# Fused attention and gated recurrence on eight cores: the order of the front, quarter products behind row maxima, a third score bank

## The chip, the cores and the metric

One Trainium2 chip, all 8 cores. Each core works on 2 of the 16 batch entries, with no exchange between cores. The time is device microseconds of the slowest core.

## The reference

Two layers, each added to its input; T = 256 rows, E = 256 features, 16 heads of 16.

```python
query = seq2 + b_self
k = (concat([seq1 + b_prev, seq2 + b_self]) @ Wk + bk)   # per head
v = (concat([seq1, seq2]) @ Wv + bv)
score_prev = q . k[:, :l1] * SCALE ; score_self = (q * k[:, l1:]).sum(-1) * SCALE
weights = softmax(concat([masked(score_prev), score_self]))
x = x + (weights[:-1] @ v[:l1] + weights[-1] * v[l1:]) @ Wo + bo
ctx = causal_ema(x, tau_ctx)
gated = x * sigmoid([x, ctx] @ Wg.T + bg)
traces = ema of gated * mod for 16 time constants, blended by softmax(blend)
out = (gelu(x @ Wsoma.T + bsoma) * sigmoid(temporal @ Wtemp.T + btemp)) @ Wout.T
x = x + layernorm(out) * gamma + beta
```

## The kernel before, in words

Everything is written by hand in raw engine programs: the order of each engine's instructions is the order of the source, and engines meet at semaphores. PSUM has eight banks in four pairs, m, s, o and x; a list `uses` gives each stage its bank and the signal that frees it.

**Front.** The loads come on SP's queue: `cols`, `wq`, `x2t[0]`, `wk`, `xt[0]`, `x2t[1]`, `xt[1]`, `wv`, then small constants. A product of the front is the sum of three fp32r products of 256 columns, because each operand is split in a top part (VectorE `cut`, L898, then a ScalarE copy `cut_copy`, L703) and a rest (`rest`, L903 on VectorE, L1282 on GpSimd for `wk` and `wv`). `split_product` (L390) makes 12 matmuls for one of the ten products q, k, ks, vs, vp of two entries: query, key, key of the second sequence, value of the second and of the first. The bias that a shift of the input makes (`b_self @ Wq` and its like) is a product by itself (`bias_product`, L372, 4 written matmuls of 1 or 2 columns each time), with matmuls of constants (`keep_warm`, L411) around it.

**Splitting q and k.** ScalarE writes q and k in full (`projection`, L708), then a bf16 high part (L714); VectorE takes the residue (`middle`, L912), ScalarE its bf16 middle part, VectorE the low part (`lower`, L917). DMAs (`stack_parts`, L302) put the six pairs of parts on 96 partitions for each head, so that one bf16 matmul with 97 rows gives a score. SP issues them in the order of the list, k's high part of entry 0 goes by GpSimd.

**Maxima and scores.** For each of 32 heads `max_scores` (L446, two matmuls) fills an m bank, and VectorE reduces it (`maximum`, L941). Eight heads' maxima make a negative row in three bf16 parts (`top_parts`, on VectorE, in four stages), which TensorE transposes (`top_rows`, L455), ScalarE copies (L739), and SP puts in the stack. `scores` (L466) makes the transposed scores less the maximum in one of two s banks, ScalarE takes the exponential (`weights`, L753), and `values` (L479, 16 matmuls of 32 columns' weight) multiplies four heads at a time. TensorE's order: 16 maxima of entry 0 with a constant matmul or a stage behind each; then maximum h+1 of entry 1 and scores h of entry 0; then scores of entry 1 with the later stages of entry 0 between them (`between`).

**Behind it** come the projection, the recurrence as products with decay matrices (`near`, `far`), the gates and the layer norm of both entries, interleaved. The change leaves that part in place.

## Time and profile before

| | |
|---|---|
| median of 3 runs | 126.13 us (124.94 to 126.97) |
| the profiled execution | 125.37 us |
| its span, slowest core (core 3) | 123.6 us |
| spans of the 8 cores | 121.6 to 123.6 us |
| busy: PE, DVE, ACT, POOL | 106.6, 82.8, 52.6, 40.1 us |

The profiled execution's 125.37 us is its span and 1.77 us outside it. All stretches and rows are of that execution, on core 3 unless a row says otherwise.

### The profile page before, as it was taken

The numbers are of one execution on the slowest core, as the hardware profiler recorded it, in microseconds if no ns is written. First come the engines' busy times: TensorE is split into PE (matmuls) and PEld (weight loads), VectorE is DVE, ScalarE is ACT, GpSimd is POOL, SyncE is SP. The second block draws the span as 40 slices with busy tenths as digits, with TensorE's granted clock in tenths as the row PEclk, the third lists the DMA queues.
The fourth block names the chain that finished last, engine by engine and source line by source line (L and its number), as shares of the span: only waits on it lengthen the run. The fifth ranks groups of instructions, "written<-read, shape, count | busy, mean of one in ns | idle before, by whom it ended". The sixth has DMA issues, their size and how long they took to land.

```text
span 123.6 us, 1987 instructions; the slowest of 8 cores (121.6 to 123.6 us)
## 1 busy us (share of the span) xinstructions
PE 106.6 (86%) x701; PEld 76.9 (62%) x701; DVE 82.8 (67%) x186; ACT 52.6 (43%) x106; POOL 40.1 (32%) x57
## 2 busy tenths in 40 slices
PE   5899999996867979996899898797999999899830
PEld 1469999983622435452675465576779988798410
DVE  2389937519799897986685992156997266709671
ACT  4144686692651047784767541637311212020200
POOL 6427406000341003000039920008364828541120
PEclk9999999999995599999999999999999999999997
DMA  3894037877785000000000000000000000000202
GB/s 59 192 325 103 15 92 227 257 213 211 185 290 191 4 5 0 7 0 4 5 4 0 0 5 0 0 0 0 0 0 5 3 3 0 0 0 0 85 0 85
DMA packets 6905, 7.95 MB, mean 64 GB/s; under 512 B 1486, under 2 KB 4880, under 8 KB 6896
## 3 DMA queue, kind: packets, MB, share of 16 engines
q1 hardware_dynamic: 6688, 7.44, 21.1%
q0 software_dynamic: 208, 0.40, 1.2%
q8 instruction: 5, 0.08, 0.3%
q14 instruction: 4, 0.03, 0.1%
HBM read 4.03 MB, written 0.52 MB: 37 GB/s over the span
## 4 chain that ended last, share of the span: by engine, by line
PE 59%; DVE 15%; issue 10%; POOL 5%; DMA 3%; ACT 3%; POOLq 1%; DVEq 0%; SPq 0%; ACTq 0%
PE x_bank L390 8%; PE o_bank L479 7%; PE o_bank L372 6%; DVE row_max L941 6%; PE x_bank L372 6%; PE m_bank L446 5%; PE s_bank L466 5%; POOL qk_room L1325 4%; DMA soma_room<-in_wq 3%; PE m_bank L523 3%; PE m_bank L390 2%; PE s_bank L390 2%; PE o_bank L411 2%; DVE qf L1001 2%; PE m_bank L372 2%
## 5 line engine op out<-in xcount | busy, mean ns | idle before, releaser
L753 ACT ACTIVATE probs<-s_bank 128x512 f32<-128x512 f32 x32 | 18.4, 597 | 16.7 <-PE s_bank L466 16.4
L941 DVE TENSOR_REDUCE row_max<-m_bank 128x2 f32<-128x512 f32 x32 | 21.2, 688 | 6.2 <-PE m_bank L446 6.1
L446 PE MATMUL m_bank<-k_stack,q_stack 97*128 97x256 bf16 x64 | 14.1, 307 | 4.1 <-DVE row_max L941 3.5
L446 PEld LDWEIGHTS m_bank<-k_stack,q_stack 97*128 97x128 bf16 x64 | 4.7, 103 | 12.9 <-DVE row_max L941 10.6
L466 PE MATMUL s_bank<-q_stack,k_stack 100*128 100x256 bf16 x64 | 11.7, 274 | 0.9 <-ACT probs L753 0.7
L479 PE MATMUL o_bank<-probs,v_ones 128*32 128x256 f32 x128 | 8.6, 385 | 1.6 <-ACT probs L753 1.6
L1316 POOL TENSOR_TENSOR state_in<-far_in,mod_n 128x512 f32<-128x512 f32 (+1 forms) x4 | 4.6, 1168 | 12.0 <-DVE mod_n L1015 12.0
L466 PEld LDWEIGHTS s_bank<-q_stack,k_stack 100*128 100x128 bf16 x64 | 5.4, 99 | 4.6 <-ACT probs L753 2.9
L1325 POOL TENSOR_TENSOR qk_room<-qk_room 128x448 f32<-128x448 f32 (+2 forms) x6 | 5.9, 978 | 7.1 <-DVE qk_room L1044 7.0
L411 PE MATMUL o_bank<-warm 128*128 128x512 bf16 x18 | 6.9, 545 | 1.4 <-DVE warm L1104 1.4
L1325 POOL TENSOR_TENSOR qk_room<-qk_room,v_self 128x384 f32<-128x384 f32 (+3 forms) x8 | 5.9, 743 | 2.6 <-DVE v_self L1044 1.4
L479 PEld LDWEIGHTS o_bank<-probs,v_ones 128*32 128x32 f32 x128 | 3.3, 109 | 4.8 <-ACT probs L753 2.8
L411 PE MATMUL s_bank<-warm 128*128 128x512 bf16 x13 | 6.3, 485 | 0.0
L1334 POOL TENSOR_SCALAR soma_room<-blend,pow_col 128x256 f32<-128x256 f32 x2 | 1.1, 554 | 15.7 <-DVE blend L1176 15.7
L1306 POOL TENSOR_TENSOR self_pv<-v_self,self_p 128x512 f32<-128x512 f32 x2 | 2.5, 1242 | 9.4 <-issue 9.4
L1295 POOL TENSOR_TENSOR far_in<-consts,sp 128x768 f32<-128x768 f32 x1 | 1.5, 1491 | 12.0 <-DVE sp L1148 12.0
L411 PEld LDWEIGHTS o_bank<-warm 128*128 128x128 bf16 x18 | 2.2, 134 | 4.3 <-issue 2.2
L1001 DVE TENSOR_TENSOR_SCAN qf<-sp_u,x1t 128x256 f32<-128x256 f32 x4 | 4.7, 1210 | 0.0
L1329 POOL TENSOR_TENSOR rstd<-var_eps,minus_half 128x2 f32<-128x2 f32 x2 | 1.4, 706 | 8.7 <-DVE var_eps L1086 8.7
L1026 DVE SCALAR_TENSOR_TENSOR kf<-qf,x1t 128x512 f32<-128x512 f32 x2 | 1.6, 824 | 3.8 <-ACT qf L800 3.8
L703 ACT ACTIVATE x_top<-x_bits 128x512 fp32r<-128x512 f32 x4 | 2.5, 630 | 3.3 <-DVE x_bits L898 3.3
L975 DVE TENSOR_TENSOR den<-s_bank,self_p 128x16 f32<-128x16 f32 x2 | 0.3, 170 | 4.9 <-PE s_bank L488 4.9
(297 smaller groups left out, 282.0 us busy)
## 6 DMA issues: line engine op xcount, KB each, us to landing
q_stack<-qk_room SPq DMA_DIRECT2D x12, 128.0 KB, 2.9
k_stack<-qk_room SPq DMA_DIRECT2D x9, 128.0 KB, 2.4
x2t<-in_x2t SPq DMA_DIRECT2D x2, 256.0 KB, 5.5
xt<-in_xt SPq DMA_DIRECT2D x2, 256.0 KB, 6.1
wg<-in_wg SPq DMA_DIRECT2D x1, 512.0 KB
out<-result SPq DMA_DIRECT2D x2, 256.0 KB, 2.0
k_stack<-qk_room POOLq DMA_DIRECT2D x3, 128.0 KB, 3.3
soma_room<-in_wq SPq DMA_DIRECT2D x1, 256.0 KB, 3.9
```

Of the source, the lines that this page charges most:

```text
L372: ins = mm(dst, lhs(k), rhs(k), start=(k == (kbs[0] if first is None else first)), stop=(k == (kbs[-1] if last_of is None else last_of)))
L390: last = mm(dst[:, E * n:E * n + E], x[:, k, blk(n)], y[:, k, :], start=(k == 0 and i == 0), stop=(k == NB - 1 and i == 2))
L411: mm(dst[:, :], warm[:, 0:P], warm[:, :], start=True, stop=True)
L446: last = mm(dst[:, T * t:T * t + T], q_stack[b][rows, slot(h), blk(t)], k_stack[b][rows, slot(h), :], start=True, stop=True)
L466: last = mm(dst[:, T * k:T * k + T], k_stack[b][rows, slot(h), blk(k)], q_stack[b][rows, slot(h), :], start=True, stop=True)
L479: last = mm(dst[32 * j:32 * j + 32, T * (g % 2):T * (g % 2) + T], v_ones[b][:, k, h, :], probs[:, h % 8, k, :], start=(k == 0), stop=(k == ...
L523: last = mm(dst[:, T * e:T * e + T], wg[:, k, blk(e)], x1t[b][:, k, :] if k < NB else ctx_t[:, k - NB, :], start=(k == 0), stop=(k == 2 * ...
L753: fn(probs[:, h % 8, :, :], halves(bank_of[f"a{h}", b]), ACT.Exp).then_inc(probs_ready.sem, 1)
L941: v.reduce_max(row_max[b][:, :, h], halves(bank_of[f"m{h}", b]), AX.X).then_inc(max_ready.sem, 1)
L1001: last = v.tensor_tensor_scan(ctx_t[:, c, :], sp_u[:, 0:1].to_broadcast([P, T]), x1t[b][:, c, :], 0.0, ALU.mult, ALU.add)
L1316: last = g.tensor_tensor(state_in[:, lo:hi, :], far_in[:, lo:hi, :], mod_n[:, k, :].unsqueeze(1).to_broadcast([P, hi - lo, D]), ALU.mult)
L1325: g.tensor_tensor(rows, rows, near_p[n % len(near_p)][:, :, 0:CH - n], ALU.add).then_inc(near_added.sem, 1)
```

## The change

1. **Biases.** `bias_product` is gone. The host appends the shift as two columns to each transposed input (`TX = T + 2`), so loads, cuts and copies have 516 elements a partition instead of 512, and the products of entry 0 have 258 columns; column 256 of the bank is the bias (`bias_of`).
2. **q and k.** They are made block by block (`by_block`), each block of entry 0 in its own bank. ScalarE writes the high part straight from PSUM (`high`), VectorE takes the residue from PSUM (`middle`); kf is written no more, and qf later (`whole_q`). `SCALE` moves into the exponential.
3. **GpSimd** makes the rest of `wq`, the low parts of entry 1, the mask rows' DMAs and the scaling of `far_out` and `pow_col`.
4. **Small work** (softplus, halved biases, blend softmax) goes ahead of the maxima.
5. **TensorE's order.** 14 constant matmuls open the program; q, k and ks of entry 0 and q and k of entry 1 come first, and ks of entry 1 and all four value products follow in quarters of three matmuls behind maxima (`after_max`). There are no constant matmuls between maxima. Scores start at step 14 of one loop over 32 maxima (`LAG`), `values` goes in halves of 8 matmuls, and scores 9 to 17 rotate over three banks.
6. **DMAs.** ScalarE issues the transposed maximum's DMA itself; five late weights are loaded before the stacks of entry 1, the other four after the first maximum row has landed.

```diff
-            split_product("vs", pe_vs, 0, x2_parts[0], wv_parts)
-            split_product("vp", pe_vp, 0, x_parts[0], wv_parts)
...
+            after_max = {**quarters(0, ks_of, 1), **quarters(4, vs_of, 0), **quarters(8, vp_of, 0),
+                         **quarters(12, vs_of, 1), **quarters(18, vp_of, 1)}
...
+            for n in range(B * H + LAG):
+                if n >= LAG:
+                    s = n - LAG
+                    scores(s // H, s % H)
+                if n < B * H:
+                    max_scores(n // H, n % H)
...
+                    if n in after_max:
+                        product_of, b, ns, ks = after_max[n]
+                        product_of(b, ns, ks)
+                    if n == 9:
+                        top_rows(0, 0)
+                    if n == 12:
+                        self_of(1)
+                if n >= LAG:
+                    if s >= 5 and s % 4 in (1, 2):
+                        values((s // 4 - 1) // 4, (s // 4 - 1) % 4, s % 4 - 1)
...
+            def bias_of(bias, name, made, source, e):
+
+                wait(dve, made, 0, e + 1)
+                v.tensor_tensor(bias[:, e:e + 1], bank_of[f"{name}{e}", 0][:, T:T + 1],
+                                cols[:, COLS[source] + e:COLS[source] + e + 1], ALU.add).then_inc(biases_made, 1)
...
-                v.tensor_tensor(res[ALL], whole[b][ALL], part[b][0], ALU.subtract).then_inc(res_made.sem, 1)
+                for e in es:
+                    wait(dve, high, b, e + 1 if b == 0 else NB)
+                    v.scalar_tensor_tensor(res[:, e, :], block_of(name, b, e), bias[:, e:e + 1], part[b][0][:, e, :],
+                                           ALU.add, ALU.subtract).then_inc(res_made.sem, 1)
...
+            rest(wq_parts[1], wq, wq_bits, wq_cut, wq_rested)
+            constant_rows(pool, 1)
             rest(wk_parts[1], wk, wk_bits, wk_cut, wk_rested)
```

TensorE, among the maxima of entry 0, before, from head 4 on (`m_bank` a maximum's scores, `warm` the constant operand, `self_prod` the self scores of entry 1):

```order
L446 MATMUL m_bank0<-k_stack0,q_stack0 128x256 x2
L411 MATMUL s_bank1<-warm 128x512
L446 MATMUL m_bank1<-k_stack0,q_stack0 128x256 x2
L430 MATMUL x_bank1<-head_of,self_prod 128x8 x4
L446 MATMUL m_bank0<-k_stack0,q_stack0 128x256 x2
```

The same place now:

```order
L474 MATMUL m_bank0<-k_stack0,q_stack0 128x256 x2
L390 MATMUL x_bank0<-wv_rest,x2_top0 128x256
L390 MATMUL x_bank0<-wv_top,x2_rest0 128x256
L390 MATMUL x_bank0<-wv_top,x2_top0 128x256
L474 MATMUL m_bank1<-k_stack0,q_stack0 128x256 x2
```

A quarter of a value product stands where a constant matmul stood, and the maximum behind it waits in its queue for it.

TensorE, where maxima of entry 1 and scores of entry 0 alternate, before:

```order
L466 MATMUL s_bank1<-q_stack0,k_stack0 128x256 x2
L479 MATMUL o_bank0<-probs,v_ones0 32x256 x8
L446 MATMUL m_bank1<-k_stack1,q_stack1 128x256 x2
L466 MATMUL s_bank0<-q_stack0,k_stack0 128x256 x2
L446 MATMUL m_bank0<-k_stack1,q_stack1 128x256 x2
```

The same place now:

```order
L474 MATMUL m_bank1<-k_stack1,q_stack1 128x256 x2
L507 MATMUL o_bank0<-probs,v_ones0 32x256 x4
L494 MATMUL s_bank1<-q_stack0,k_stack0 128x256 x2
L474 MATMUL m_bank0<-k_stack1,q_stack1 128x256 x2
L507 MATMUL o_bank0<-probs,v_ones0 32x256 x4
L494 MATMUL x_bank1<-q_stack0,k_stack0 128x256 x2
```

A group of `values` stands in two halves with a score and a maximum between them, and a score may go to `x_bank1`.

VectorE, ahead of its first maximum (`row_max`), before (`self_pv` and `attn` hold residues, `qk_room` the parts):

```order
L935 SCALAR_TENSOR_TENSOR self_prod<-s_bank0,bias_ks,qf0 128x256 [waits q_ready,pe_ks]
L935 SCALAR_TENSOR_TENSOR self_prod<-s_bank0,bias_ks,qf0 128x256
L912 TENSOR_TENSOR self_pv<-qf1,qk_room1 128x512 [waits q_mid,q_high]
L917 TENSOR_TENSOR qk_room1<-self_pv,qk_room1 128x512 [waits q_mid]
L912 TENSOR_TENSOR attn<-kf1,qk_room1 128x512 [waits k_mid,k_high]
L941 TENSOR_REDUCE row_max0<-m_bank0 128x2 [waits pe_max]
```

The same place now, up to the instruction ahead of the first maximum:

```order
L1194 TENSOR_TENSOR blend_t<-blend_t,blend_m 128x32 [waits set_dve]
L973 TENSOR_TENSOR bias_ks<-o_bank0,cols 128x1 [waits q_ready,pe_ks,set_dve]
L973 TENSOR_TENSOR bias_ks<-o_bank1,cols 128x1
L977 SCALAR_TENSOR_TENSOR self_prod<-o_bank0,bias_ks,qf0 128x256 [waits biases_made]
L977 SCALAR_TENSOR_TENSOR self_prod<-o_bank1,bias_ks,qf0 128x256
L946 SCALAR_TENSOR_TENSOR self_pv<-s_bank0,bias_q,qk_room1 128x256 [waits q_high,q_mid]
L946 SCALAR_TENSOR_TENSOR self_pv<-s_bank0,bias_q,qk_room1 128x256 [waits q_high]
L1201 TENSOR_REDUCE blend_s<-blend_t 128x2 [waits set_act]
L1202 RECIPROCAL blend_s<-blend_s 128x2 [waits set_dve]
L1203 TENSOR_SCALAR blend_s<-blend_s 128x2 [waits set_dve]
L1204 TENSOR_TENSOR blend_t<-blend_t,blend_s 128x32 [waits set_dve]
L1206 COPY blend_8<-blend_t 128x256 [waits set_dve]
```

The low part of q and the residue of k have left this place, and the blend softmax has come in.

## Rows read from the trace of the kernel before

**Rows 1.** Spans and mean granted TensorE clock of two cores.

```profile
core 2: 121.7 us, clock 0.989
core 3: 123.6 us, clock 0.967
```

**Rows 2.** Busy time by stretch: PE, PEld, DVE, ACT, POOL; PEclk, DMA, GB/s.

```profile
0.00:27.26 27.26, 25.21 (x147) 21.61 (x148) 15.30 (x28) 15.58 (x29) 10.07 (x21) 1.00 0.60 164
27.26:43.84 16.58, 13.12 (x70) 6.63 (x69) 14.79 (x30) 5.04 (x12) 2.99 (x2) 0.79 0.59 172
43.84:78.30 34.46, 30.87 (x278) 17.95 (x275) 25.43 (x65) 20.50 (x41) 9.29 (x14) 1.00 0.01 2
78.30:123.60 45.30, 37.41 (x214) 30.71 (x210) 27.25 (x64) 11.47 (x25) 17.72 (x20) 0.98 0.03 12
```

**Rows 3.** Timeline of VectorE and ScalarE in the front: start, duration, instruction.

```profile
5.17 0.43 DVE L898 TENSOR_SCALAR o_t<-soma_room 128x512 int32<-128x512 int32 x1 [2.46 <-DMA soma_room<-in_wq]
...
8.45 1.49 DVE L898 TENSOR_SCALAR x_bits<-xt 128x512 int32<-128x512 int32 x1 [0.22 <-DMA xt<-in_xt]
...
11.06 0.43 DVE L898 TENSOR_SCALAR x_bits<-x2t 128x512 int32<-128x512 int32 x1
...
19.80 0.69 DVE L917 TENSOR_TENSOR qk_room<-attn,qk_room 128x512 bf16<-128x512 f32 x1 [0.70 <-ACT qk_room L714]
...
19.13 0.63 ACT L714 ACTIVATE qk_room<-attn 128x512 bf16<-128x512 f32 x1 [0.76 <-DVE attn L912]
19.67 0.82 ACT L708 ACTIVATE qf<-m_bank,bias_q 128x256 f32<-128x256 f32 x2
```

**Rows 4.** Timeline of GpSimd in the front.

```profile
8.39 1.27 POOL L1282 TENSOR_TENSOR wk_rest<-mixed,o_t 128x512 fp32r<-128x512 f32 x1 [3.57 <-DVE o_t L898]
...
10.08 1.65 POOL L1287 TENSOR_SCALAR mask_rows<-iota_k,lens 2x256 bf16<-2x256 f32 x1
```

**Rows 5.** The tile k_stack: its DMAs on SP (ns), and landing of all.

```profile
L302 SPq DMA_DIRECT2D k_stack<-qk_room x9: 585/593/1390, 19.9 to 29.5; - x9
...
DMA to landing us min/median/max: 2.3/2.5/4.5
```

**Rows 6.** Timeline of VectorE, from the first maximum on.

```profile
27.26 0.69 DVE L941 TENSOR_REDUCE row_max<-m_bank 128x2 f32<-128x512 f32 x1 [2.50 <-PE m_bank L446]
...
33.16 1.26 DVE L1151 TENSOR_TENSOR blend_t<-blend_t,blend_m 128x32 f32<-128x32 f32 x1
34.45 2.49 DVE L941 TENSOR_REDUCE row_max<-m_bank 128x2 f32<-128x512 f32 x4
```

**Rows 7.** Busy time by stretch, around the fall of TensorE's clock.

```profile
36.50:43.40 6.90, 6.17 (x24) 2.39 (x23) 6.21 (x14) 0.37 (x1) 1.07 (x1) 0.52 0.33 104
33.20:36.60 3.40, 1.78 (x11) 0.62 (x9) 3.37 (x5) 1.96 (x7) 1.69 (x2) 1.00 0.88 270
```

**Rows 8.** The chain that ended last: start, share, what.

```profile
19.05 2.82 PE s_bank L390 x24
...
23.27 0.79 PE o_bank L430 x8
...
42.39 0.43 PE m_bank L446 x2
...
47.18 0.22 PE s_bank L466 x2
...
48.16 1.00 PE o_bank L479 x16
...
60.38 1.09 PE m_bank L488 x8
...
72.94 3.46 PE m_bank L523 x16
```

**Rows 9.** Timeline: the second maximum row's copy, and the score that needs it.

```profile
47.93 0.36 ACT L739 ACTIVATE top_t<-x_bank 24x256 bf16<-24x256 bf16 x1
...
50.56 0.39 PE L466 MATMUL s_bank<-q_stack,k_stack 100*128 100x256 bf16 x2
```

More of the change, by code:

```diff
@@ L109, in build @@
         ident = sb("ident", [P, P])
+        wq_parts, wk_parts, wv_parts = ([sb(f"w{n}_{part}", [P, NB, E], F32R) for part in ("top", "rest")]
+                                        for n in "qkv")
         head_of = sb("head_of", [P, H // NB])
@@ L400, in projected, with natural @@
                 last.then_inc(done.sem, 1)
+            def natural(name, done, b, rows, weights, ts=range(NB), ks=range(NB)):
+                for t in ts:
+                    dst = bank(name, b) if t == 0 and 0 in ks else bank_of[name, b]
+                    split_product(dst[:, E * t:E * t + E], done,
+                                  [lambda k, p=p: p[:, k, blk(t)] for p in rows],
+                                  [lambda k, p=p: p[:, k, :] for p in weights], ks, t == NB - 1)
             def flipped(name, done, b, src):
@@ L411, in keep_warm, with by_block @@
                 mm(dst[:, :], warm[:, 0:P], warm[:, :], start=True, stop=True)
+            def by_block(name, done, b, weights, rows, each_block, es=range(NB), ks=range(NB)):
+                for e in es:
+                    if b == 0:
+                        dst = bank(f"{name}{e}", b)[:, 0:TX]
+                    else:
+                        dst = (bank(name, b) if e == 0 and 0 in ks else bank_of[name, b])[:, T * e:T * e + T]
+                    n = TX if b == 0 else T
+                    split_product(dst, done, [lambda k, p=p: p[:, k, blk(e)] for p in weights],
+                                  [lambda k, p=p: p[:, k, 0:n] for p in rows], ks, each_block or e == NB - 1)
             def q_of(b):
@@ L558, in from_states @@
             def from_states(b):
+                pe.wait_ge(set_pool, POOL_PREPARED)
                 dst = bank("yt", b)
@@ L646, in output_bias @@
                 last.then_inc(set_pe, 1)
-            values(0, 3)
-            between = {1: [lambda: top_rows(1, 1)], 2: [lambda: sums_natural(0)], 3: [blend_rows], 4: [output_bias],
-                       7: [lambda: attended(0)], 9: [lambda: attention_out(0)],
-                       12: [lambda: hidden(0)], 14: [lambda: input_gate(0)]}
-            for h in range(H):
-                scores(1, h)
-                if h >= 5 and h % 4 == 1:
-                    values(1, h // 4 - 1)
-                for stage in between.get(h, ()):
-                    stage()
@@ L658, in _, with quarters @@
-            values(1, 3)
+            pe.wait_ge(set_dve, 1)
+            for _ in range(WARM):
+                keep_warm(o_bank[1])
+            pe.wait_ge(wq_copied, 1)
+            pe.wait_ge(wq_rested, 1)
+            q_of(0)
+            pe.wait_ge(wk_copied, 1)
+            pe.wait_ge(wk_rested, 1)
+            k_of(0)
+            ks_of(0)
+            q_of(1)
+            k_of(1)
+            pe.wait_ge(loaded_ident, 48)
+            self_of(0)
+            def quarters(first, product_of, b):
+                return {first + NB * n + k: (product_of, b, (n,), (k,)) for n in range(NB) for k in range(NB)}
@@ L660, in _ @@
+            for k in range(NB):
+                values(1, 3, k)
             sums_natural(1)
@@ L1293, in _, with lower @@
             pool.wait_ge(loaded_consts, 32)
-            pool.wait_ge(set_dve, DVE_BIAS + 2)
+            pool.wait_ge(set_dve, DVE_SOFT)
+            rest(wv_parts[1], wv, wv_bits, wv_cut, wv_rested)
+            def lower(part, res, mid, low):
+                wait(pool, mid, 1, 1)
+                g.tensor_tensor(part[1][2], res[:, :, :], part[1][1], ALU.subtract).then_inc(low.sem, 1)
+            lower(q_part, q_res, q_mid, q_low)
             step(g.tensor_tensor(far_in[:, :, :], c_far_e, sp[:, 0:D].unsqueeze(1).to_broadcast([P, 6 * CH, D]),
```

495 lines of the change are left out of this document (239 added, 256 removed).

## The prediction

> **What bounds the kernel now.** I read the spans of the cores first, then the stretches, the timelines of the engines, and last the chain. Core 3 ends last, 1.9 us behind core 2, with the lower clock [rows 1]: part of its time is the luck of the clock. I cut its span at three events [rows 2]: the first row maximum at 27.26, the first scores at 43.84, the last value product at 78.30. In the front and between 43.84 and 78.30 TensorE is busy about 90%; between 27.26 and 43.84 VectorE is (14.79 of 16.58 us), and the clock is 0.79 there. The last 45.30 us are the recurrence, whose order the change leaves alone. So three stretches can change: the way to the first maximum, the maxima before any score, and scores, maxima and values together.
>
> **Step 1, up to the first maximum (27.26 before).** TensorE works up to it through nine of the ten split products, and VectorE waited 2.50 us for it [rows 6]. The change takes four products (vs and vp of entry 0, ks and vs of entry 1) out of the way: 48 matmuls at 2.82/24 = 0.12 us [rows 8], 5.6 us. What is late next? I follow the new order.
>
> - VectorE. GpSimd now makes the rest of wq. A VectorE operation that meets one of GpSimd's on whole tiles waits: the cut at 8.45 took 1.49 us where it takes 0.43 [rows 3], because GpSimd had begun at 8.39 [rows 4]; one of 32 elements took 1.26 [rows 6]. wq is cut by 5.6 [rows 3], GpSimd's rest of it ends at 6.9. The cut of x2t[0] then starts at 6.9, its rest ends about 8.05, q starts at 8.1. The cut of xt[0] is held by the rest of wk until about 9.8 again; its rest ends at 10.95, 0.3 later than before.
> - k of entry 0 then runs from 11.0 to 12.4 at full clock or to 13.6 at half. The high part of a block is 0.41 us of ScalarE (0.82 for two), a middle part 0.63 [rows 3]. With two residues of 0.4 between them, and the rest of x2t[1] and q's low part ahead of it, k's low part is ready at 16.0 (half clock: 16.9), where before it started at 19.80 and took 0.69 [rows 3]: 3.5 to 4.5 us earlier.
> - Its DMA is issued by 17.5 to 18.4 at 0.59 each, and lands 2.3 to 4.5 later [rows 5]: at 20 to 23.
> - Meanwhile VectorE has the cut and rest of xt[1], the cut of wv (ends 17.6 to 18.5), and the blend maximum, whose second operation meets GpSimd's rest of wv: held to about 19 to 20. Then biases and self products to 20.4 to 21.3, residue of q for entry 1 (after ScalarE's high part at 21.3) to 22.1, and five small operations of the blend softmax, 1.1 us: the first maximum at 23.3, or 24.2 on a core that was at half clock, or 0.8 more if the softmax's copy meets GpSimd's low part of q.
>
> TensorE has the self scores (0.79 [rows 8]) and the first maxima's scores done by 22. So VectorE is the bound of this stretch, not TensorE. I take 24.0: **minus 3.3 us**. Bounds: 23.2 and 26.2, the last if the stacks land at their slowest and the locks add up.
>
> A rule bears on this. In the rows, VectorE's cut at 11.06 took its 0.43 [rows 3] while GpSimd's mask rows, on 2 partitions, ran from 10.08 for 1.65 us [rows 4]: no wait. The Trainium skill (SBUF — State Buffer, Who interferes with whom) says that whichever of the two starts first has the shared ports for its whole instruction and the other fully blocks, without regard to the number of partitions. By that rule the rest of xt[0] would be held by the mask rows to 11.85, 0.9 later, and the first maximum would be at 24.9. By the row it is not; the sum goes by the row.
>
> **Step 2, first maximum to first scores (16.58 before).** A maximum costs 2.49/4 = 0.62 us [rows 6]. Before, 18 maxima's scores stood in TensorE's queue ahead of the first scores; now 14 do. The softplus and blend work that VectorE had here (the row at 33.16 is one of its operations, 1.26 us held by GpSimd [rows 6]) is gone. And TensorE waited there: in the 3.40 us before 36.60 it was busy 1.78, then its clock fell to half for 6.9 us [rows 7], in which it, not VectorE, set the pace (0.43 for a maximum's scores and as much for a constant matmul [rows 8]). Now: 9 maxima 5.6, residue of k 0.8, self products 0.8 and the eight heads' parts 1.0 make 8.2, so the first row is ready at 32.2; transpose 0.3, copy 0.36, and from the copy's end at 48.29 to the score at 50.56 it was 2.27 us [rows 9], so that the DMA lands at about 35.1. TensorE comes there at about 35.3: 5 more maxima by VectorE, and the self scores of entry 1 in front. The clock: TensorE waits in 18.6 to 23.9 as it did before 36.60, and I count on a fall. At half clock a step is 0.43 for the maximum's scores and 3 x 0.21 = 0.64 for the quarter, 1.07 against 0.62; but VectorE's other work lies in these steps, and TensorE is then never idle. In the trace full clock came back during unbroken work. I take 0.3 to 0.7 us: first scores at 35.6, a stretch of 11.6, **minus 5.0 us**. Bounds: minus 6.5 (no fall) and minus 2 (half clock in all of it: 14 x 1.07 = 15.0).
>
> **Step 3, first scores to the last values (34.46 before).** TensorE's work here, at full clock: 32 scores at 0.22 to 0.23, 7.4; 18 maxima's scores, 4.1 (14 before, 3.2); 8 groups of values at 1.00, 8.0; 6 quarters at 0.35, 2.1 (none before); three transposed rows 0.6; and the seven stages of entry 0 behind the scores, from the sums' 1.09 to the gate's 3.46, 8.9 [rows 8]. Before 28.1, now 31.1. So 6.4 us of the 34.46 were waits: a group of values of 1.00 us holds back the next maximum's scores, VectorE runs dry, then TensorE waits for it. Halves of 0.5 fit in a maximum's 0.62, and a third bank takes ScalarE's 0.60 off the path. What stays: the maximum rows' DMAs, 2.27 us from copy to score, with TensorE there 0.7 and 0.5 us early for two of them by my count; the last exponential, 0.7; and about 0.9 of loose ends. 31.1 + 2.8 = 33.9: **minus 0.6 us**. ScalarE has room: 20.50 of 34.46 busy [rows 2], and four DMA issues of about 0.7 each. Bounds: 31.1 (minus 3.4) and 31.1 + 6.4 = 37.5 (plus 3.0).
>
> **What costs nothing.** The softplus chain goes where VectorE stood idle for 2.46 us until wq landed [rows 3]; without that cover its seven tiny operations would cost 1 to 2 us at the very start. The five late loads move no stack: TensorE needs entry 1's only at the sixteenth maximum. Blend rows and the near weights come earlier, and nobody waited for them. Two more columns are under 1%. If that cover is gone, it is the late loads: `output_bias` waits for all nine, the last four issued after 35; 20 us of cover.
>
> **Step 4, the tail (45.30 before):** nothing, 0 within 0.5.
>
> **Sum.** 3.3 + 5.0 + 0.6 = 8.9: span 114.7, and with the 1.77 us outside it 116.5 against 125.37. The median of the runs was 0.76 above the profiled execution, so **117.2 us**.
>
> **The rivals.**
>
> - *The front does not move* (0.14). GpSimd's locks and the stacks' landing keep the first maximum at 26.7 or later. For it: six more operations of GpSimd beside VectorE's. Against: k's low part is 3.5 us earlier in its chain. Then 0.6 + 5.0 + 0.6: 119.9 us.
> - *The waits of step 3 stay* (0.12). TensorE's fuller queue is the bound and still waits 6.4 us: VectorE's parts, ScalarE's copies and the DMAs give them back. 37.5 instead of 33.9: minus 3.3, minus 5.0, plus 3.0, 120.8 us.
> - *The gain goes elsewhere* (0.04): both of these at once: minus 0.6, minus 5.0, plus 3.0, 123.5 us, and with a little more lost within 2% of before.
> - *Slower* (0.04). There are no constant matmuls between maxima any more, and TensorE waits from 18.6 to 23.9, so its clock falls and stays at half. Price: step 2 at 15.0 is 3.4 more than I count; in the 18 combined steps 14.4 us of work double, 14.4 more; together 17.8 against a gain of 8.9: 135.0 us. It decides from 11.4 us of loss on, all of step 2 and 8 us of step 3. For it: the fall at 36.60 after 1.6 us of waiting. Against: in the 6.9 us at half clock with 6.17 busy [rows 7] the clock came back, and quarters are denser than the constant matmuls were.
>
> **How the numbers follow.** My forecast has 0.66, with its own range 114.5 to 119.5. A measurement of this kernel tells about 2% from no change, 2.5 us. The first case and the first two rivals are faster by more than that: 0.92; within 2% 0.04, slower 0.04. The range of 8 in 10 takes in both rivals on the near side and the bounds of steps 1 to 3 partly at once: 113.0 to 121.5.
>
> **What would show it.** Right: first maximum at 23.3 to 24.9 with VectorE busy before it; first scores at 35 to 36.5; TensorE over 90% busy from there to 68 to 69.5, no 0.3 us gap behind each group of values; the last 45.3 us as before. Wrong: a first maximum that waits for TensorE or a DMA; a clock under 0.7 past 31; gaps at scores 0, 8, 16 and 24 of over 1.5 us; a tail that is longer.

## The result, and the profile after

The changed kernel takes 120.25 us (median of 4 runs, 119.99 to 120.43), the kernel before 125.64 in the same comparison: a ratio of 0.9587, 95% interval 0.9522 to 0.9652. It is faster by 5.4 us, where 8.9 were forecast (117.2 us). The profiled execution took 120.31 us, its span 118.5. Line numbers in rows are those of each run's own kernel. In the table of experiments below, times are medians of all executions of a kernel, while ratios and intervals leave out those in a slower state, in which some cores show a lower granted clock and the time is some per cent longer.

The spans of the cores, slowest and fastest, which answer to [rows 1]:

```profile
core 2: 118.5 us, clock 0.956
...
core 4: 117.0 us, clock 0.985
```

Busy time by stretch on core 2, cut at the same three events as [rows 2] (columns as there; rows of the changed kernel in this section are of core 2, those of the kernel before of core 3):

```profile
0.00:23.45 23.45, 17.11 (x92) 12.48 (x92) 15.19 (x42) 15.79 (x32) 14.86 (x28) 0.91 0.79 181
23.45:35.73 12.28, 10.76 (x70) 9.32 (x70) 10.70 (x24) 3.16 (x7) 4.55 (x5) 0.75 0.68 165
35.73:73.28 37.55, 34.65 (x304) 20.39 (x302) 26.33 (x58) 22.00 (x43) 9.12 (x14) 1.00 0.11 30
73.28:118.50 45.22, 37.37 (x210) 30.77 (x210) 27.61 (x64) 11.46 (x25) 17.72 (x20) 1.00 0.03 12
```

The first maximum comes at 23.45 instead of 27.26, the first scores 12.28 us behind it instead of 16.58 (VectorE is busy for 10.70 us in that stretch, 14.79 before), the tail is 45.2 us as before. But the third stretch grew from 34.5 to 37.5 us. TensorE is busy in it for 34.65 us (30.87 before), at full clock.

The third stretch in two parts, cut where the last maximum's scores start; first the kernel before, then after:

```profile
43.84:56.02 12.18, 11.19 (x109) 5.58 (x106) 10.41 (x27) 8.81 (x18) 1.06 (x1) 1.00 0.01 2
56.02:78.37 22.35, 19.74 (x174) 12.37 (x170) 15.02 (x38) 11.69 (x23) 8.23 (x13) 1.00 0.01 3
```

```profile
35.73:53.05 17.32, 15.47 (x142) 9.14 (x141) 13.44 (x30) 11.44 (x23) 1.06 (x1) 1.00 0.23 63
53.05:73.22 20.17, 19.17 (x163) 11.24 (x162) 12.89 (x29) 10.56 (x21) 8.06 (x13) 1.00 0.01 1
```

TensorE's timeline of that stretch (start, duration, instruction, the wait before it and what ended it). These are all its waits of 0.15 us and more, and one half of a values group at 46.55:

```profile
38.69 0.39 PE L494 MATMUL s_bank<-q_stack,k_stack 100*128 100x256 bf16 x2 [0.28 <-ACT probs L773]
...
40.85 0.39 PE L474 MATMUL m_bank<-k_stack,q_stack 97*128 97x256 bf16 x2 [0.69 <-DVE row_max L983]
...
44.92 0.39 PE L494 MATMUL s_bank<-q_stack,k_stack 100*128 100x256 bf16 x2 [0.30 <-DMA q_stack<-top_t]
...
46.00 0.39 PE L494 MATMUL s_bank<-q_stack,k_stack 100*128 100x256 bf16 x2 [0.47 <-ACT probs L773]
46.23 0.38 PE L474 MATMUL m_bank<-k_stack,q_stack 97*128 97x256 bf16 x2
46.55 0.64 PE L507 MATMUL o_bank<-probs,v_ones 128*32 128x256 f32 x8
47.12 0.39 PE L494 MATMUL s_bank<-q_stack,k_stack 100*128 100x256 bf16 x2
...
55.92 0.39 PE L494 MATMUL s_bank<-q_stack,k_stack 100*128 100x256 bf16 x2 [0.26 <-ACT probs L773]
...
72.15 1.07 PE L507 MATMUL o_bank<-probs,v_ones 128*32 128x256 f32 x16 [0.69 <-ACT probs L773]
```

Each wait is single, and the rows name an exponential, a maximum or a DMA as what ended it; together they are 2.7 us. A half of the values holds TensorE for 0.57 us (46.55 to 47.12), and the matmul pair ahead of it for 0.32 (46.23 to 46.55), where a pair takes 0.23 otherwise. The 0.69 at 40.85 goes back to VectorE, which was held by GpSimd. VectorE and GpSimd at that place, and the same two in the front:

```profile
10.46 0.70 DVE L932 TENSOR_TENSOR x_rest<-xt,x_bits 128x516 fp32r<-128x516 f32 x1
...
22.12 1.30 DVE L1206 COPY blend<-blend_t 128x256 f32<-128x256 f32 x1
23.45 1.29 DVE L983 TENSOR_REDUCE row_max<-m_bank 128x2 f32<-128x512 f32 x2
...
39.04 0.94 DVE L1003 CAST top_part<-top_res 128x16 bf16<-128x16 f32 x1
```

```profile
10.56 1.62 POOL L1320 TENSOR_SCALAR mask_rows<-iota_k,lens 2x256 bf16<-2x256 f32 x1
...
22.11 1.16 POOL L1335 TENSOR_TENSOR qk_room<-self_pv,qk_room 128x512 bf16<-128x512 f32 x1 [2.48 <-ACT qk_room L728]
23.23 1.53 POOL L1338 TENSOR_TENSOR far_in<-consts,sp 128x768 f32<-128x768 f32 x1
...
38.89 1.06 POOL L1353 TENSOR_TENSOR self_pv<-v_self,self_p 128x512 f32<-128x512 f32 x1 [9.14 <-ACT self_p L764]
```

The clock. The product matmul at 22.62 takes 0.33 us where 0.28 is usual: the clock falls there. Since 15 us TensorE had been idle for 0.68, 0.62, 0.26 and 0.73 us; its wait of 1.24 us for VectorE comes only after the fall. From 24.20 to 29.4 us a maximum's scores and a quarter take 1.05 to 1.09 us (24.20 to 25.25 is one step) instead of 0.60; the stretch has a granted clock of 0.51, that is 1.2 of 2.4 GHz. Each of the eight cores has such a fall between 21 and 24 us, and three of them, core 2 too, have another between 8 and 13 us. TensorE's timeline, and two stretches:

```profile
21.58 0.38 PE L474 MATMUL m_bank<-k_stack,q_stack 97*128 97x256 bf16 x2 [0.73 <-DMA q_stack<-qk_room]
...
22.62 0.33 PE L390 MATMUL o_bank<-x_top,wk_top 128*128 128x256 f32 x1
24.20 0.61 PE L474 MATMUL m_bank<-k_stack,q_stack 97*128 97x256 bf16 x2 [1.24 <-DVE row_max L983]
...
25.25 0.65 PE L474 MATMUL m_bank<-k_stack,q_stack 97*128 97x256 bf16 x2
```

```profile
8.00:13.00 5.00, 4.18 (x21) 3.95 (x22) 3.18 (x10) 2.46 (x5) 3.87 (x5) 0.66 0.73 179
22.60:29.40 6.80, 5.56 (x27) 4.61 (x26) 6.06 (x11) 2.25 (x5) 5.09 (x5) 0.51 1.00 223
```

### The profile page after: what moved, and what is told of

It reads as the page before. It is cut to its first block, busy times and chain, and to the rows that moved or that the text cites. A ratio compares the mean times of both kernels' runs of the same rounds, so it can differ in the third digit from the quotient of the medians.

```text
span 118.5 us, 1938 instructions; the slowest of 8 cores (117.0 to 118.5 us)
## 1 busy us (share of the span) xinstructions
PE 99.9 (84%) x674; PEld 73.0 (62%) x674; DVE 79.8 (67%) x187; ACT 52.4 (44%) x106; POOL 46.3 (39%) x66
## 4 chain that ended last, share of the span: by engine, by line
PE 46%; DVE 22%; issue 11%; DMA 6%; ACT 5%; POOL 5%; POOLq 1%; SPq 1%; DVEq 0%
PE o_bank L507 7%; PE x_bank L381 5%; PE m_bank L474 5%; PE s_bank L494 5%; DMA x2t<-in_x2t 5%; PE o_bank L381 4%; POOL qk_room L1372 4%; DVE row_max L983 4%; PE m_bank L552 3%; PE x_bank L390 3%; DVE x_rest L932 2%; DMA q_stack<-top_t 2%; DVE qf L1041 2%; PE o_bank L390 2%; PE m_bank L381 2%
## 5 line engine op out<-in xcount | busy, mean ns | idle before, releaser
L773 ACT ACTIVATE probs<-s_bank 128x512 f32<-128x512 f32 x29 | 16.9, 598 | 10.5 <-PE s_bank L494 9.6
L494 PE MATMUL s_bank<-q_stack,k_stack 100*128 100x256 bf16 x58 | 10.8, 276 | 1.3 <-ACT probs L773 1.0
L507 PE MATMUL o_bank<-probs,v_ones 128*32 128x256 f32 x128 | 10.0, 390 | 0.7 <-ACT probs L773 0.7
L494 PEld LDWEIGHTS s_bank<-q_stack,k_stack 100*128 100x128 bf16 x58 | 4.2, 99 | 6.3 <-ACT probs L773 2.9
L507 PEld LDWEIGHTS o_bank<-probs,v_ones 128*32 128x32 f32 x128 | 2.6, 108 | 3.9 <-issue 2.1
L390 PE MATMUL x_bank<-wv_rest,x_top 128*128 128x256 f32 x12 | 5.0, 414 | 0.0
L1041 DVE TENSOR_TENSOR_SCAN qf<-sp_u,x1t 128x256 f32<-128x256 f32 x4 | 3.9, 1025 | 0.0
L390 PE MATMUL x_bank<-wv_top,x_rest 128*128 128x256 f32 x12 | 3.8, 314 | 0.0
L390 PE MATMUL x_bank<-wv_top,x_top 128*128 128x256 f32 x12 | 3.7, 308 | 0.0
L718 ACT ACTIVATE x_top<-x_bits 128x516 fp32r<-128x516 f32 x4 | 2.5, 634 | 2.6 <-DVE x_bits L927 2.6
```

The lines of the kernel that those rows point to most:

```text
L390: last = mm(dst, x(k), y(k), start=(k == 0 and i == 0), stop=(k == NB - 1 and i == 2))
L494: last = mm(dst[:, T * k:T * k + T], k_stack[b][rows, slot(h), blk(k)], q_stack[b][rows, slot(h), :], start=True, stop=True)
L507: last = mm(dst[32 * j:32 * j + 32, T * (g % 2):T * (g % 2) + T], v_ones[b][:, k, h, :], probs[:, h % 8, k, :], start=(k == 0), stop=(k == ...
L773: fn(probs[:, h % 8, :, :], halves(bank_of[f"a{h}", b]), ACT.Exp, scale=SCALE).then_inc(probs_ready.sem, 1)
L1041: last = v.tensor_tensor_scan(ctx_t[:, c, :], sp_u[:, 0:1].to_broadcast([P, T]), x1t[b][:, c, :], 0.0, ALU.mult, ALU.add)
```

## The experiments

In the table the first three columns of stretches are means over the eight cores of one profiled execution, each core cut at its own events: start to first maximum, from there to the first scores, from there to the last values. The edits are shown shortened: braces and words stand for code. The tail was 45.2 us in all but the last three, where it was 44.9.

| kernel | us | ratio to before, 95% | first max. | to scores | to last values |
|---|---|---|---|---|---|
| before | 125.64 | | 26.66 | 16.05 | 34.38 |
| the changed kernel | 120.25 | 0.952 to 0.965 | 23.04 | 12.11 | 37.50 |
| values whole | 120.99 | 0.959 to 0.967 | 22.89 | 12.06 | 37.96 |
| two banks | 119.93 | 0.951 to 0.959 | 23.05 | 12.16 | 37.17 |
| constants in the gaps | 121.01 | 0.956 to 0.968 | 22.73 | 11.59 | 37.50 |
| gate behind the scores | 119.65 | 0.950 to 0.957 | 23.02 | 11.84 | 36.66 |
| softmax later | 121.00 | 0.955 to 0.963 | 22.56 | 12.25 | 38.08 |
| SP issues | 120.98 | 0.956 to 0.966 | 23.02 | 12.04 | 37.52 |
| products early, whole | 122.45 | 0.964 to 0.976 | 23.19 | 11.99 | 38.58 |
| four products in front | 124.65 | 0.986 to 0.993 | 26.97 | 12.47 | 37.90 |
| products early, filled | 122.19 | none | 22.80 | 11.98 | 36.91 |
| waits removed | 117.42 | 0.932 to 0.941 | 23.06 | 11.91 | 34.93 |
| rows earlier | 117.70 | 0.936 to 0.945 | 22.90 | 12.22 | 34.95 |
| rows earlier, constants | 116.83 | 0.927 to 0.935 | 23.12 | 11.53 | 34.96 |

The third stretch repeats within 0.1 us from core to core where no clock falls, so differences of 0.1 us between two means count there; in the times of whole kernels 0.5 us are about what the intervals allow.

**Values whole.**

```diff
-if s >= 5 and s % 4 in (1, 2): values(..., s % 4 - 1)
+if s >= 5 and s % 4 == 1:
+    for k in range(NB): values(..., k)
```

> The changed kernel with each group of values in one piece of 16 matmuls again, instead of two halves of 8. In the changed kernel's profile a half holds TensorE for 0.57 us, and the matmul ahead of it for 0.32 instead of 0.22; a whole group in the kernel before held it for 1.00 with the same 0.1 ahead. So a half costs 0.67, a whole 1.11: each of the 8 extra switches costs about 0.25 us. My theory (TensorE's own work grew, the switches are 2.0 us of it, and the halves buy little back, since waits before were only 3.6 us in this stretch): the stretch from first scores to last values falls from 37.5 to about 36.0, the kernel to 118.5 to 119.5 us. Rival (the halves do what they look meant to do: a whole group starves VectorE of maxima and then TensorE waits, 0.3 to 0.4 us for each of 3 to 4 groups beside maxima, and ScalarE too): the stretch stays at 37.5 or grows, 120.3 us or more, with TensorE's waits for row_max up by over 1.5 us.

Measured: 120.99 us. On the six cores whose clock did not fall, the first part of the stretch takes 17.88 us (17.33 with halves), the second 19.74 (20.17); together 37.62. Busy time by stretch on one of them:

```profile
35.94:53.82 17.88, 15.20 (x142) 9.41 (x141) 13.34 (x30) 11.41 (x23) 1.06 (x1) 1.00 0.20 61
53.82:73.56 19.74, 18.34 (x163) 11.77 (x162) 12.97 (x29) 10.20 (x21) 8.29 (x13) 1.00 0.01 1
```

Neither account holds. TensorE is busy 1.1 us less than with halves (33.54 against 34.65), for 7 groups fewer, where I expected 2.0 for 8; and it idles 1.2 us more (4.1 against 2.9), so the stretch is no shorter. The rival had the time, but not its sign: the wait for a maximum stayed at 0.70 us, while the wait for the maximum row's DMA grew from 0.30 to 0.98. Halves are worth 0.55 us beside maxima, and cost 0.43 behind them. On two cores the clock fell in the first part, which took 19.1 and 19.4 us there. On one of them, core 3, it fell behind two waits, 0.95 us for a DMA and 0.47 for an exponential, and the values at 46.53 took 1.91 us:

```profile
44.91 0.39 PE L494 MATMUL s_bank<-q_stack,k_stack 100*128 100x256 bf16 x2 [0.95 <-DMA q_stack<-top_t]
...
45.99 0.39 PE L494 MATMUL s_bank<-q_stack,k_stack 100*128 100x256 bf16 x2 [0.47 <-ACT probs L774]
...
46.53 1.91 PE L507 MATMUL o_bank<-probs,v_ones 128*32 128x256 f32 x16
```

**Two banks.** `THREE = range(0)`.

> The changed kernel with two score banks throughout, instead of three for scores 9 to 17. My theory: TensorE is the bound in that part and ScalarE is ahead of it (it waits for scores 0.5 us at a time from 46 to 49 us), so the third bank is worth 0 to 0.5 us: 120.2 to 120.8 us. Rival (ScalarE's 0.60 us was on the path and the third bank took it off): each score from 9 to 17 waits for an exponential, 0.2 to 0.3 us each, plus 1.5 to 2.5 us: 121.8 to 122.8 us.

Measured: the stretch 37.17 instead of 37.50, so the third bank costs 0.33 us here, which neither account allowed for. The trace points to its numbering: score 9 takes `three[9 % 3]`, which is s_bank[0], and score 8 is in that bank too, so score 9 waits 0.47 us for score 8's exponential. With two banks it starts without a wait (TensorE's timeline, score 9 at 45.73):

```profile
45.51 0.38 PE L474 MATMUL m_bank<-k_stack,q_stack 97*128 97x256 bf16 x2
45.73 0.38 PE L494 MATMUL s_bank<-q_stack,k_stack 100*128 100x256 bf16 x2
```

**Constants in the gaps.**

```diff
 ks_of(0)
+for _ in range(3): keep_warm(m_bank[0])
 q_of(1)
+for _ in range(3): keep_warm(m_bank[0])
 k_of(1); self_of(0)
+for _ in range(4): keep_warm(m_bank[0])
...
+if n == 1: six times keep_warm(x_bank[0])
```

> The changed kernel with 16 constant matmuls into banks that nobody reads then: 3 ahead of q and 3 ahead of k of entry 1, 4 behind the self scores, 6 behind the second maximum's scores, where TensorE waits 0.6 to 1.2 us each time. In the changed kernel's profile TensorE's clock is half from about 22.6 to 29.4 us, and six maxima step at 1.09 us instead of 0.6 to 0.7. My theory (the waits of TensorE let the clock fall, and at full clock VectorE sets the pace): granted clock of the stretch from the first maximum to the first scores rises from 0.75 to over 0.9, the stretch falls from 12.3 to about 11.3, the kernel by 0.7 to 1.3 us to about 119.2. Rival 1 (VectorE is the bound there anyway, 10.7 of 12.3 us busy, and the 0.3 to 0.4 us it waits come back elsewhere): within 0.3 us of 120.25. Rival 2 (the clock falls for another reason than idling): clock stays 0.75, time not lower.

Measured: seven cores of eight at a clock of 0.99 to 1.00, first scores 11.38 us behind the first maximum; spans 116.5 to 117.4. But core 2 still fell to half clock (13.04 us) and ended last at 118.4. The mean span fell by 0.8 us, the kernel's time, which is the slowest core's, did not (121.01). So the theory had the stretch right and the time wrong. VectorE is busy for 10.51 of the 11.38 us: at full clock it sets the pace. What the fall costs differs from core to core: in the changed kernel the stretch took 12.91 us on core 0 and 11.38 on core 5, whose clock fell too but for less of it; the mean of the eight is 0.7 above 11.38. The stretch at full clock, core 3 of this run:

```profile
22.87:34.25 11.38, 9.59 (x76) 7.76 (x75) 10.51 (x24) 3.16 (x7) 4.57 (x5) 1.00 0.77 182
```

The same stretch in the changed kernel, core 0 and core 5:

```profile
22.59:35.50 12.91, 11.63 (x79) 9.97 (x77) 10.88 (x24) 3.16 (x7) 4.56 (x5) 0.79 0.61 158
...
23.31:34.69 11.38, 9.71 (x74) 8.02 (x72) 10.50 (x24) 3.17 (x7) 4.56 (x5) 0.91 0.83 180
```

**Gate behind the scores.** `input_gate(0)` from score 30 to score 31.

> The changed kernel with the input gate of entry 0 (16 matmuls, 3.6 us of TensorE) behind the last scores instead of ahead of them. In the changed kernel the last values wait 0.69 us for the last exponential. My theory: the gate covers the exponential and the wait goes: minus 0.6 to 0.7 us, 119.6 us. Rival (what comes behind, entry 1's sums and ScalarE's table load, takes it back): no change.

Measured: 119.65 us, the stretch 36.66: minus 0.84. The wait that the edit removed stands in its row with 0.69; the section on the prediction comes back to the 0.15 between them.

**Softmax later.** `blend_softmax()` moved behind maximum 22.

> The changed kernel with VectorE's five operations of the blend softmax behind the 23rd row maximum instead of ahead of the first. In the changed kernel they run from 21.28 to 23.42, the last of them 1.30 us instead of 0.4 because GpSimd works on whole tiles beside it, while the first maximum's scores are there at 21.9; behind the 23rd maximum VectorE waits 0.4 to 0.8 us at a time. My theory (VectorE is the bound ahead of the first maximum and up to the first scores): first maximum at about 22.2, 0.9 to 1.4 earlier, and TensorE waits less at the third maximum, so the clock falls later or less; the first scores 1.0 us earlier, the time behind them unchanged: 119.0 to 119.5 us. Rival (the first scores wait for something else, the maximum rows' DMA or TensorE's quarters at half clock): the first maximum earlier but the first scores within 0.3 us of where they were, 120.2 us.

Measured: first maximum 0.5 us earlier, the first scores 0.3 earlier, but the stretch behind them 0.58 longer: 121.00 us, where the theory had 119.0 to 119.5. Where I had seen VectorE wait, it is on the path: the next maximum starts 1.77 us behind the one before it (45.98), where in the changed kernel it was 1.08. VectorE's timeline (the copy takes 0.29 here, against 1.30 beside GpSimd):

```profile
46.59 0.17 DVE L1201 TENSOR_REDUCE blend_s<-blend_t 128x2 f32<-128x32 f32 x1
...
47.43 0.29 DVE L1206 COPY blend<-blend_t 128x256 f32<-128x256 f32 x1
47.75 0.69 DVE L983 TENSOR_REDUCE row_max<-m_bank 128x2 f32<-128x512 f32 x1
```

**SP issues.** The maximum rows' DMAs on SP's queue, as in the kernel before.

> The changed kernel with the four DMAs of the maximum rows issued by SP again instead of by ScalarE. In the changed kernel each issue holds ScalarE for 0.7 to 1.3 us, and three of TensorE's waits for an exponential (1.0 us together) lie just behind one. My theory: the stretch from first scores to last values falls by 0.2 to 0.6 us from 37.50, the kernel to 119.7 to 120.1 us. Rival (ScalarE's queue has the issue for its own copy's sake, and SP's wait, or the late loads now behind it, cost as much): no change or up to 0.5 us more.

Measured: the stretch 37.52, no difference. So ScalarE's issues hold up nothing that TensorE waits for in this stretch. That the whole kernel's median is 0.7 us higher is not explained by it; the intervals of the two ratios overlap.

**Products early, whole.**

```diff
 self_of(0)
+ks_of(1)
...
+if n == 1: vs_of(0); vp_of(0)
-after_max = {ks 1 at 0, vs 0 at 4, vp 0 at 8, vs 1 at 12, vp 1 at 18}
+after_max = {vs 1 at 3, vp 1 at 8}
```

ScalarE's copies of the values are put in the matching order, and the last product (vp 1) goes to another bank.

> The changed kernel with three of the five moved products as whole products where TensorE waits: ks of entry 1 behind the self scores (in the wait for the stacks), vs and vp of entry 0 behind the second maximum's scores; vs and vp of entry 1 in quarters behind maxima 3 to 6 and 8 to 11; vp of entry 1 in the output bank. No quarter is left behind the first scores, where 20 matmuls (2.4 us) of them stood. My theory (TensorE's work is the bound behind the first scores and each quarter there costs its full 0.36 us; ahead of them VectorE is the bound): first maximum as it was (23.0), first scores at the earliest seen, 11.4 behind it; from there to the last values 35.1 to 35.6 instead of 37.50: 117.3 to 118.2 us. Rival (the stretch waits for exponentials, maxima and DMAs, and quarters fill waits that exist anyway): 36.8 or more behind the first scores, 119.3 us or more.

Measured: 122.45 us. My theory fell: with 18 matmuls (2.2 us; the 2.4 for 20 that I expected counted two too many) less behind the first scores the first part took 17.1 to 19.8 us instead of 17.33. The slowest core's stretch, and TensorE's timeline on it:

```profile
35.48:54.96 19.48, 17.53 (x122) 7.71 (x123) 13.38 (x30) 10.38 (x21) 1.06 (x1) 0.74 0.20 56
```

```profile
38.71 0.39 PE L474 MATMUL m_bank<-k_stack,q_stack 97*128 97x256 bf16 x2 [0.62 <-DVE row_max L983]
...
40.27 0.61 PE L474 MATMUL m_bank<-k_stack,q_stack 97*128 97x256 bf16 x2 [0.95 <-DVE row_max L983]
40.81 1.08 PE L507 MATMUL o_bank<-probs,v_ones 128*32 128x256 f32 x8
```

Without the quarters TensorE is faster than VectorE for the first maxima (0.44 against 0.62 us each), waits 0.62 and 0.95, and then everything takes twice as long: the half group at 40.81 takes 0.85 to the next start.

**Four products in front.**

```diff
 self_of(0)
+ks_of(1); vs_of(0); vp_of(0); vs_of(1)
-after_max = {... all five products}
+after_max = {vp 1 at 18}, a constant matmul behind maxima 3 to 13
```

> The changed kernel with four products (ks of entry 1, vs and vp of entry 0, vs of entry 1) whole and ahead of the first maximum again, as in the kernel before, constant matmuls in the place of the quarters behind maxima 3 to 13; vp of entry 1 stays in quarters behind maxima 18 to 21. My theory (the front's gain is TensorE's, 5.6 us of products taken out of its way, until VectorE is the bound): TensorE is done with the self scores at 20.5, plus 5.6 is 26.1, first maximum at 26.2 to 26.4 instead of 23.0; from there to the first scores VectorE's pace, 10.5 to 11.4; the stretch behind them 0.7 us shorter (two quarters less): 122.0 to 123.0 us. Rival (the front's gain came from the earlier stacks and VectorE's order, not from the products): first maximum before 25, 120.5 to 121.5 us.

Measured: 124.65 us, 4.4 more than the changed kernel. The first maximum comes at 26.3 to 28.7 (26.97 in the mean), and VectorE waits 3.55 us for it on each core, here the slowest:

```profile
28.72 1.29 DVE L988 TENSOR_REDUCE row_max<-m_bank 128x2 f32<-128x512 f32 x2 [3.55 <-PE m_bank L474]
```

The first maximum is 3.9 us later than in the changed kernel, which is my theory, if 0.6 us beyond its 26.2 to 26.4. So the gain of the front is these four products, out of the way of the first maximum. The two stretches behind it are longer than I expected by 1.0 us or more each, with the clock at 0.84 to 0.93 in the first part of the last one, where TensorE had less to do. But the kernel's time alone would mislead here. The stretch from the first maximum to the first scores still takes 12.47 us where the kernel before had 16.05, and the last one 37.90 where it had 34.38: the gain of the one does not hang on these products, and the loss of the other is not their quarters alone. The two nearly cancel.

**Products early, filled.** As products early, whole, with nine constant matmuls behind maxima 13 to 22.

> The kernel with whole products in TensorE's waits and no quarters behind the first scores, and now one constant matmul (0.21 us) behind maxima 13 to 18 and 22, two behind maximum 21, where the quarters stood. Without them the stretch from the first scores to the last maximum was 17.1 to 19.8 us instead of 17.33, and the granted clock in it 0.74 to 0.91 instead of 1.00. My theory (quarters taken away left TensorE waiting 0.6 to 1.0 us for maxima, the clock fell to half behind these waits, and that cost more than the 2.4 us of work saved): with the fill the clock stays 1.00 and that part takes 16.0 to 16.8 us, the kernel 118.5 to 119.3 us. Rival (the order of ScalarE's copies or VectorE's pace is the bound there, and the clock only its sign): clock at 1.00 but 17.1 us or more, 119.5 us or more.

Measured in the profiled execution (119.63 us): clock 1.00, and the first part at 16.71 to 16.81 us on all cores, the upper end of my theory. In the other executions of this kernel one to three cores had a clock of about 0.95 and were 3 us longer, so there is no ratio. So the clock explains up to 3 us of the loss with whole products (16.7 against 17.1 to 19.8). The nine constant matmuls are 1.9 us of work in place of 2.2 us of quarters, and the part is 0.6 us shorter than in the changed kernel; what it would take at full clock with neither, no run shows, since the clock fell on every core of the version without them. VectorE, for which TensorE waited there at two maxima, is the likely bound.

```profile
34.58:51.37 16.79, 14.83 (x130) 7.72 (x131) 13.25 (x30) 10.41 (x21) 1.06 (x1) 1.00 0.21 65
```

**Waits removed.**

```diff
-three[s % 3]
+three[(s + 2) % 3]
+wait(pool, top_chain, 0, 12)        # ahead of self_values(0)
-values in halves for all s
+values in halves for s < 17, whole behind that
-30: input_gate(0)
+31: input_gate(0)
```

> The changed kernel with four edits, each at one of TensorE's waits or switches behind the first scores: (a) the third bank taken in another order, so that score 9 does not follow score 8 into the same bank (it waits 0.47 us for score 8's exponential); (b) GpSimd's product of self values waits until VectorE has made the second half's parts, so that the part at 39.04 takes 0.17 and not 0.94 us (TensorE waits 0.69 us behind it); (c) from score 17 on, values whole again (0.43 us less from the last maximum to the last values in the run with whole values); (d) the input gate behind the last scores (0.84 us in its own run). My theory (what is left in this stretch is TensorE's work plus such single waits, and they add up): first scores to last maximum 17.33 - 0.47 - 0.69 = 16.2 us; last maximum to last values 20.17 - 0.84 - 0.43 = 18.9 us; together 35.1 instead of 37.50: 117.8 to 118.3 us. Rival (a wait removed comes back at the next one, as the third bank and the halves did: VectorE or the maximum rows' DMA is then the bound): the first part stays above 16.8 us, the sum above 35.8: 118.7 us or more.

Measured: 117.42 us, and the first part shorter than expected, 15.94 (16.2), the second as expected, 18.98 (18.9). VectorE's part takes 0.16 instead of 0.94 us. The stretch on the slowest core, and VectorE's timeline:

```profile
36.33:52.33 16.00, 15.27 (x143) 9.19 (x141) 12.47 (x30) 11.37 (x23) 1.06 (x1) 1.00 0.22 69
52.33:71.30 18.97, 18.25 (x163) 11.76 (x162) 12.87 (x29) 10.19 (x21) 8.76 (x13) 1.00 0.01 2
```

```profile
39.64 0.16 DVE L1006 CAST top_part<-top_res 128x16 bf16<-128x16 f32 x1
```

The waits add up, here: four small edits take 2.57 us out of 37.50. The tail was 0.3 us shorter as well; the cause of that stays open.

**Rows earlier.** `top_rows(0, 1)` and its copy one score earlier.

> The version with the waits removed, and the second half's maximum rows of entry 0 transposed, copied and sent one score earlier (behind score 4 instead of 5), now that VectorE's parts are ready in time. In the version before it TensorE waits 0.35 us for that DMA at score 8. My theory (a single wait again, it goes and the rest stays): first scores to last maximum 15.94 - 0.35 = 15.6 us, the kernel 0.35 less, 117.1 us. Rival (ScalarE's exponentials of scores 3 and 4 come later by the copy and the issue, 0.3 + 0.7 us, and TensorE waits for them at scores 5 and 6): 15.9 us or more, no gain.

Measured: no gain, 15.97 instead of 15.94. The rival had the number, but its waits at scores 5 and 6 did not come. The DMA's wait of 0.35 went, and the next one stood at score 9: its bank still holds the values of entry 1 until ScalarE has copied them out.

```profile
44.64 0.39 PE L494 MATMUL x_bank<-q_stack,k_stack 100*128 100x256 bf16 x2 [0.23 <-ACT v_ones L749]
```

**Rows earlier, constants.** The same, with 7 and 7 constant matmuls behind the self scores and behind the second maximum.

> The same, with 7 constant matmuls behind the self scores of entry 0 and 7 behind the second maximum's scores, where TensorE waits for the stacks and for VectorE. In the run with 16 constant matmuls the usual core came to the first scores 11.38 us behind the first maximum instead of 12.1, with a granted clock of 0.99 to 1.00 over the span, but one or two cores of eight still fell to half clock and ended last. My theory (the fall costs 0.7 to 1.0 us on each core that has it, and the slowest of eight decides the time): the mean span of the cores falls by 0.7 us or more, the kernel's time by 0 to 0.7 us, not by the whole 0.9, and its spread over the runs grows. Rival (constant matmuls delay the first maxima, or the fall comes later and dearer): the kernel slower by 0.3 us or more.

Measured: 116.83 us, the fastest of all, 3.4 below the changed kernel. Six cores reach the first scores 11.4 us behind the first maximum; the other two took 11.84 and 12.03 with the clock at 1.00 too, so not all of the scatter is the clock's. The mean span falls by 0.5 us, from 115.0 to 114.5, and the time by 0.9, where I had 0.7 or more and at most 0.7; and the spread did not grow (116.25 to 117.36).

## Why the prediction was right and where it was not

**Step 1, right in its mechanism.** 24.0 was forecast, 22.6 to 23.45 came (mean 23.04; minus 3.6 where minus 3.3 was forecast); five cores came ahead of the lower bound of 23.2. On all eight VectorE goes into the first maximum without a wait. The three cores whose clock fell between 8 and 13 us have the latest, 23.31 to 23.45, the other five 22.6 to 23.1. Two smaller terms missed in opposite directions, so that the size is in part luck: `blend_t` was not held, 0.19 us at 18.26, since it started 0.05 us ahead of GpSimd, and the copy of the softmax met GpSimd's low part of q, 1.30 us instead of 0.29, for which the forecast would have added 0.8. The rival rule on the mask rows found no case: the rest of xt[0] began at 10.46, 0.10 us ahead of them, and took its usual 0.70; the first maximum was not at 24.9. The row that the sum went by is not the whole of the record either: on five other cores of the kernel before, the cut beside the mask rows took 0.58 us instead of 0.43, which is a short hold, not one to the end of GpSimd's 1.15 us. That the products in front were the old bound is shown by putting them back: 26.97.

**Step 2, right in kind, its size a little off.** First scores at 35.6 forecast, 34.3 to 35.7 came; the stretch was 12.1 in the mean instead of 11.6, minus 3.9 instead of minus 5.0, of which 0.5 is that core 3 before was above its mean (16.58 against 16.05). The fall of the clock came, on core 2 behind the wait for the stacks and ahead of the long one for the third maximum, and cost 0.7 us in the mean (0 to 1.5 by core) where 0.3 to 0.7 was taken: at full clock the stretch is 11.38. That it is shorter because fewer maxima and less small work stand in it agrees with VectorE's busy time (14.79 to 10.70), but no run takes these apart.

**Step 3, wrong.** Forecast minus 0.6, measured plus 3.1 (34.38 to 37.50); it is the rival "the waits of step 3 stay" by its time, and by its cause in part. The term that failed is "So 6.4 us of the 34.46 were waits", with the 3.6 of them that the new order was to win. The row of the stretch says that TensorE was busy for 30.87 [rows 2], so it was idle for 3.6 us, not 6.4. But the idle time is not all that a wait costs. A pair of matmuls stands in the timeline with 0.38 us, and undisturbed the next pair starts 0.22 behind its start. The first two rows of the stretch before:

```profile
43.84 0.38 PE L466 MATMUL s_bank<-q_stack,k_stack 100*128 100x256 bf16 x2
44.46 0.39 PE L446 MATMUL m_bank<-k_stack,q_stack 97*128 97x256 bf16 x2 [0.24 <-DVE row_max L941]
```

From start to start it is 0.62 us, so 0.40 are lost, and the bracket shows 0.24: the other 0.16 count as busy. The timeline has 13 such stops in the stretch before and 9 after. My estimate from these rows, with 0.15 to 0.16 for each stop: TensorE began nothing new for about 5.6 us before and 4.3 after. The runs bear it out. The gate behind the scores removed a wait of 0.69 and won 0.84. In the version with the waits removed, the two waits ahead of the last maximum had 0.47 and 0.69 in their brackets, and that part became 1.39 us shorter (17.33 to 15.94).

So the two terms came out like this. The waits fell by 1.3 us where 3.6 was forecast: 0.8 of my 6.4 was work that my sum had missed (the pair ahead of each of the eight groups of values holds 0.1 more), and 4.3 stayed where I had 2.8. The work grew by 4.3 where 3.0 was counted. The 3.0 are there, 18 quarter matmuls at 0.12 and four more maxima at 0.22; the rest is mostly the halves' extra switches, which I had costed at nothing (0.5 for half of 1.00; measured 0.57 and 0.1 ahead of it) and which the run with whole groups puts at 1.1.

The two edits meant for that stretch buy almost nothing as they stand: halves win 0.55 beside maxima and lose 0.43 behind them, and the third bank costs 0.33 by its numbering.

**Step 4, right**: 45.2 us before and after.

**The sum.** Means of the eight cores: minus 3.6, minus 3.9, plus 3.1, 0, which is minus 4.4; the slowest core's span gained 0.7 us more, since the profiled core 3 before was 1.3 us above its mean (123.6 against 122.3) and core 2 after only 0.6 (118.5 against 117.9). The 120.25 us lie outside the forecast's own range (114.5 to 119.5) and inside the wide one (113.0 to 121.5), close to the second rival's 120.8.

**The slower rival** (the clock falls and stays at half in the combined steps) did not happen to the changed kernel: 1.00 from 35.7 on. The runs show that it was near: take 2.2 us of quarters away and the clock falls in just these steps.

## What to carry to other kernels

Check the waits of a stretch, taken as the span less one's own sum of instructions, against the idle time of the profile: what the sum has missed looks like a gain to be had, and what the idle time shows is less than a wait costs, here by 0.16 us at each stop. And having found waits, ask of each what ends it and whether the new order changes that, before counting it as won. Work moved off one path lands on another, and is free there only beside an engine that is slower at that place. Once TensorE is the bound with single waits left, list the waits one by one with what ended each: here four such edits brought 2.8 us, half of what the whole restructuring had.

## What the runs showed of the hardware that was not expected

- A group of 32-column products beside full-width ones costs an entry: 8 matmuls took 0.57 us and 16 took 1.00, so 0.14 us is paid once a group, and the pair ahead takes 0.32 instead of 0.23. The Trainium skill (TensorEngine Tiling (Array Packing), Key Properties) says that a change of tiling mode drains TensorE; the trace agrees in that something is paid at each change, 0.24 us for a group by these rows, and 0.16 by the run with 7 groups fewer, which had 1.1 us less busy time.
- The busy time of TensorE hides a part of each wait: a wait with 0.69 us in its row gave back 0.84 when it went.
- Less work made the kernel slower through the clock: 18 matmuls fewer, waits of 0.62 and 0.95 us in their place, and the part took 17.1 to 19.8 us with the clock at 1.2 GHz in some of it, against 16.7 with constant matmuls there and a granted clock of 1.00. That clock held on all eight cores in the profiled execution alone; in the five others one to three cores ended 3 us later. In the version with constants in the gaps alone, constant matmuls in the waits gave seven cores of eight a clock of 0.99 to 1.00, and the eighth decided the time.
- VectorE operations on 16 or 256 elements a partition took 0.94 and 1.30 us beside a GpSimd operation that began up to 0.15 us earlier, while two maxima beside one took their usual 1.29 together. The Trainium skill (SBUF — State Buffer, Who interferes with whom) says that copies and casts can take the ports that VectorE shares with GpSimd, and that a reduction on trn2 never contends; the trace agrees in both.
